# Attention products in four column strips, and a slots stage that hands its buffers to the combine stage

### What is the reference?

```python
q = _rope(proj(Wq, bq)); k = _rope(proj(Wk, bk)); v = proj(Wv, bv)
scores = jnp.einsum('bhqd,bhkd->bhqk', q, k) / jnp.sqrt(HEAD_DIM)
attn = jax.nn.softmax(scores, axis=-1)
ctx = jnp.einsum('bhqk,bhkd->bhqd', attn, v)
return ctx @ Wo + bo
...
logits = jnp.einsum('bmd,dnp->bmnp', x, phi)
dispatch = jax.nn.softmax(logits, axis=0)
combine = jax.nn.softmax(logits.reshape(bsz, m, n * p), axis=-1)
slots = jnp.einsum('bmd,bmnp->bnpd', x, dispatch)
y = jnp.einsum('bnpd,nde->bnpe', slots, W) + b[None, :, None, :]
out = jnp.einsum('bnpd,bmnp->bmd', y, combine)
```

### What was edited?

In `attend`, each score, transposed-score and projection product over 128 output columns becomes four products over 32 columns each, one for each strip of the array, with the same moving operand. In the slots stage, the last chunk is taken out of the loop and makes no wrapped logits, weights or biases; a new class holds buffers that both stages share, `ident` and, in the space of `xT`, the first four logits tiles and two expert-output tiles. The slots stage issues those loads at its end and makes the first two maxima and exponentials. The combine stage loads only the last sixteenth of the first expert-output tile and what comes later.

```diff
+    STRIPS = P // 32
...
-                        ins = pe.matmul(bank[:, q, :], QT[n % NB][0:ROWS, h, t * P:(t + 1) * P],
-                                        KT[n % NB][0:ROWS, h, q * 512:(q + 1) * 512], start=True, stop=True)
+                        for w in range(STRIPS):
+                            ins = pe.matmul(bank[w * 32:(w + 1) * 32, q, :],
+                                            QT[n % NB][0:ROWS, h, t * P + w * 32:t * P + (w + 1) * 32],
+                                            KT[n % NB][0:ROWS, h, q * 512:(q + 1) * 512], start=True, stop=True)
...
-                        ins = pe.matmul(flat[:, t * D:(t + 1) * D], num[:, k, (u * TT + t) * P:(u * TT + t + 1) * P],
-                                        wo[:, k, :], start=k == 0, stop=k == KD - 1)
+                        for w in range(STRIPS):
+                            at = (u * TT + t) * P + w * 32
+                            ins = pe.matmul(flat[w * 32:(w + 1) * 32, t * D:(t + 1) * D], num[:, k, at:at + 32], wo[:, k, :],
+                                            start=k == 0, stop=k == KD - 1)
...
-                    pe.matmul(sT[:, at % 3, :], KT[g % NB][:, h, kt * P:(kt + 1) * P],
-                              QT[g % NB][:, h, step // 4 * 512:(step // 4 + 1) * 512], start=True, stop=True
-                              ).then_inc(st_done, 1)
+                    for w in range(STRIPS):
+                        ins = pe.matmul(sT[w * 32:(w + 1) * 32, at % 3, :],
+                                        KT[g % NB][:, h, kt * P + w * 32:kt * P + (w + 1) * 32],
+                                        QT[g % NB][:, h, step // 4 * 512:(step // 4 + 1) * 512], start=True, stop=True)
+                    ins.then_inc(st_done, 1)
...
+class Handed:
+    def __init__(self, st):
+        self.big = st.sb("big", [P, KD * B * T])
+        self.ident = st.sb("ident", [P, P])
+        self.nmx = [st.sb(f"nmx{j}", [P, 1]) for j in range(4)]
+        self.sm = [st.sb(f"sm{j}", [P, 1]) for j in range(4)]
...
+        quarter = KD * B * T // 4
+        self.ex = [self.big[:, j * NP:(j + 1) * NP] for j in range(4)]
+        self.y = [self.big[:, (2 + j) * quarter:(3 + j) * quarter].rearrange("p (k d) -> p k d", d=D) for j in range(2)]
...
-                with sp.Fori(0, CH) as c:
+                with sp.Fori(0, CH - 1) as c:
...
+                sp.wait_ge(logits, FLOOR + CH * NT)
+                logits_ahead(0)
+                logits_ahead(1)
+                sp.wait_ge(stored, FLOOR + 16 * (CH - 1))
+                sp.dma_start(hand.y[0][:, 0:CH - 1, :], y_d[0, 0:(CH - 1) * P, :].rearrange("(k p) d -> p k d", p=P)
+                             ).then_inc(hand.y_in[0], 16)
+                logits_ahead(2)
+                logits_ahead(3)
...
-                        token_logits(c if m < NT - AHEAD else (c + 1) % CH, (m + AHEAD) % NT)
+                        if m < NT - AHEAD:
+                            token_logits(c, m + AHEAD)
+                        elif not last:
+                            token_logits(c + 1, m + AHEAD - NT)
...
+                combine_ahead(0)
                 slots_out(CH - 1)
+                combine_ahead(1)
...
+                for n in range(2):
+                    dve.wait_ge(hand.l_in[n], 16)
+                    dve.tensor_reduce(hand.nmx[n][:], hand.ex[n], AX.X, ALU.max, negate=True).then_inc(hand.premaxed, 1)
...
-                logits_in(0)
-                sp.dma_start(ident[:], ident_d).then_inc(c_in, 16)
                 slots_in(0)
-                for n in range(1, NL):
-                    logits_in(n)
                 residual_in(0)
+                slots_in(1)
                 residual_in(1)
-                slots_in(1)
```

More of the change, by code:

```diff
@@ L2516, in _, with soft_slots @@
                         value_weight(p + 1)
-def soft_slots(nc, xn_d, xnT_d, phi, W_d, b_d, y_d, lg_d):
+class Handed:
[4 more added lines that the diff above has]
+        self.sm = [st.sb(f"sm{j}", [P, 1]) for j in range(4)]
+        self.ident_in = st.pool_dma_sem("ident_in")
+        self.l_in = [st.pool_dma_sem(f"l_in{j}") for j in range(4)]
+        self.y_in = [st.pool_dma_sem(f"y_in{j}") for j in range(2)]
+        self.premaxed = st.pool_dma_sem("premaxed")
+        quarter = KD * B * T // 4
+        self.ex = [self.big[:, j * NP:(j + 1) * NP] for j in range(4)]
+        self.y = [self.big[:, (2 + j) * quarter:(3 + j) * quarter].rearrange("p (k d) -> p k d", d=D) for j in range(2)]
+def soft_slots(nc, hand, xn_d, xnT_d, phi, W_d, b_d, y_d, lg_d, ident_d):
     CH = NP // P
@@ L2530, in soft_slots @@
         xn = st.sb("xn", [P, TILES, D])
-        xT = st.sb("xT", [P, KD, B * T])
+        xT = hand.big[:].rearrange("p (k t) -> p k t", k=KD)
         ph = st.sb("phi", [P, KD, NP])
@@ L2584, in _ @@
                 tokens(PAIRS - 1)
+                sp.dma_start(hand.ident[:], ident_d).then_inc(hand.ident_in, 16)
                 def weights(c):
@@ L2597, in _, with logits_ahead @@
                 biases(0)
-                with sp.Fori(0, CH) as c:
+                with sp.Fori(0, CH - 1) as c:
                     sp.wait_ge(y_made, FLOOR + (c * 2 + 2))
-                    weights((c + 1) % CH)
+                    weights(c + 1)
                     sp.wait_ge(y_ready, FLOOR + (c * 2 + 2))
                     sp.dma_start(y_d[:, bass.ds(c * P, P), :].rearrange("b p d -> p b d"), y[:]).then_inc(stored, 16)
-                    biases((c + 1) % CH)
+                    biases(c + 1)
+                def logits_ahead(n):
+                    u = (CH - 1) * NT + n
+                    sp.wait_ge(raw_stored[u % 3], FLOOR + 16 * (u // 3 + 1))
+                    sp.dma_start(hand.ex[n], lg_d[n * P:(n + 1) * P, :]).then_inc(hand.l_in[n], 16)
+                sp.wait_ge(logits, FLOOR + CH * NT)
[6 more added lines that the diff above has]
+                logits_ahead(3)
+                sp.wait_ge(y_ready, FLOOR + CH * 2)
+                sp.dma_start(y_d[:, (CH - 1) * P:CH * P, :].rearrange("b p d -> p b d"), y[:]).then_inc(stored, 16)
                 sp.wait_ge(stored, FLOOR + 16 * CH)
-                sp.wait_ge(w_in, FLOOR + 64 * (CH + 1))
-                sp.wait_ge(bias_in, FLOOR + 64 * (CH + 1))
             @block.gpsimd
@@ L2636, in through_experts @@
                     for h in range(2):
-                        if read is not None:
-                            pe.wait_ge(lp_read, FLOOR + (read + h))
+                        pe.wait_ge(lp_read, FLOOR + (read + h))
                         for b in range(HB):
@@ L2645, in through_experts, with turn @@
                         ins.then_inc(y_made, 1)
-                def turn(c, first):
+                def turn(c, first, last=False):
                     for m in range(NT):
                         u = c * NT + m
-                        pe.wait_ge(lp_read, FLOOR + (u + 1))
+                        if not last or m < NT - AHEAD:
+                            pe.wait_ge(lp_read, FLOOR + (u + 1))
                         if m in (1, 2) and not first:
@@ L2678, in _ @@
                 turn(0, True)
-                with pe.Fori(1, CH) as c:
+                with pe.Fori(1, CH - 1) as c:
                     turn(c, False)
+                turn(CH - 1, False, True)
                 pe.wait_ge(slT_ready, FLOOR + CH * 4)
-                through_experts(CH - 1, None)
+                through_experts(CH - 1, CH * NT - 1)
             @block.scalar
@@ L2719, in _, with combine_ahead @@
                 store(CH * NT - 1)
+                def combine_ahead(n):
+                    act.wait_ge(hand.premaxed, n + 1)
+                    act.activation(hand.ex[n], hand.ex[n], ACT.Exp, bias=hand.nmx[n][:, 0:1], accum_out=hand.sm[n][:, 0:1])
+                combine_ahead(0)
                 slots_out(CH - 1)
+                combine_ahead(1)
                 for j in range(3):
@@ L2760, in _, with soft_combine @@
                     turn(c, False)
+                for n in range(2):
+                    dve.wait_ge(hand.l_in[n], 16)
+                    dve.tensor_reduce(hand.nmx[n][:], hand.ex[n], AX.X, ALU.max, negate=True).then_inc(hand.premaxed, 1)
                 for h in range(2):
                     add_bias(CH - 1, h)
-def soft_combine(nc, lg_d, y_d, ident_d, x_d, out_d):
+def soft_combine(nc, hand, lg_d, y_d, x_d, out_d):
     SK = NP // P
@@ L2776, in soft_combine @@
     with Stage(nc, "cb") as st:
-        ident = st.sb("ident", [P, P])
-        y = [st.sb(f"y{j}", [P, SK, D]) for j in range(2)]
-        ex = [st.sb(f"ex{j}", [P, NP]) for j in range(NL)]
+        ident, y, ex, nmx, sm, l_in, y_in = hand.ident, hand.y, hand.ex, hand.nmx, hand.sm, hand.l_in, hand.y_in
         exT = [st.sb(f"exT{j}", [P, SK, P]) for j in range(2)]
-        nmx = [st.sb(f"nmx{j}", [P, 1]) for j in range(NL)]
-        sm = [st.sb(f"sm{j}", [P, 1]) for j in range(NL)]
         rs = [st.sb(f"rs{j}", [P, 1]) for j in range(2)]
@@ L2786, in soft_combine @@
```

(32 more changed lines are left out.)

### Where does the old version spend its time?

The page is one execution under the profiler, slowest core; times in us unless marked ns, Lnnn a source line. Parts: engine busy times, 40 slices in busy tenths (PEclk is TensorE's granted clock), DMA queues, the critical chain, the costliest instruction groups (busy, mean ns, idle before and its releaser), DMA issues. The chain is left out here.

```text
span 4976.5 us, 71029 instructions
## 1 busy us (share of the span) xinstructions
PE 4645.0 (93%) x28088; PEld 3030.4 (61%) x28088; DVE 3272.6 (66%) x3874; ACT 2205.3 (44%) x3585; POOL 1147.6 (23%) x854
## 2 busy tenths in 40 slices
PE   8699999999999996999996999949999999979999
PEld 5322333333333323888885455539999999968888
DVE  7588877888888880372222899956766676634443
ACT  3157777777676763222221555512222222223333
POOL 3512321313223111454442000003333333300000
PEclk9889999999999998999998999969999999989999
DMA  5634453443534325344343122156455454555553
GB/s 180 149 59 56 85 96 62 83 79 74 96 57 81 64 52 167 68 86 87 82 89 103 51 68 85 63 172 140 99 102 100 100 103 99 102 172 190 183 187 110
DMA packets 431475, 507.68 MB, mean 102 GB/s; under 512 B 29312, under 2 KB 362368, under 8 KB 422784
## 3 DMA queue, kind: packets, MB, share of 16 engines
q1 hardware_dynamic: 273536, 403.75, 30.7%
q10 hardware_dynamic: 133120, 67.12, 8.1%
q0 software_dynamic: 24576, 33.57, 4.2%
HBM read 251.43 MB, written 202.57 MB: 91 GB/s over the span
## 5 line engine op out<-in xcount | busy, mean ns | idle before, releaser
L967 DVE TENSOR_REDUCE att_nmx<-att_s 128x1 f32<-128x1024 f32 x1024 | 1207.7, 1217 | 250.1 <-PE att_s L795 248.7
L944 ACT ACTIVATE att_pt<-att_sT 128x512 f32<-128x512 f32 x2048 | 1078.8, 606 | 492.0 <-PE att_sT L847 491.1
L795 PE MATMUL att_s<-att_KT,att_QT 96*128 96x512 bf16 x2048 | 790.2, 392 | 73.4 <-DMA att_KT<-att_hi 40.2
L847 PE MATMUL att_sT<-att_QT,att_KT 128*128 128x512 bf16 x2048 | 782.2, 385 | 5.4 <-ACT att_pt L944 4.9
L2618 POOL TENSOR_TENSOR sl_lg<-sl_lg,sl_sm 128x512 f32<-128x512 f32 x256 | 319.7, 1270 | 1323.0 <-DVE sl_sm L2756 1323.0
L847 PEld LDWEIGHTS att_sT<-att_QT,att_KT 128*128 128x128 bf16 x2048 | 199.0, 98 | 628.3 <-ACT att_pt L944 463.8
L861 PE MATMUL att_o<-att_pt,att_va 128*32 128x512 f32 x4096 | 550.9, 610 | 0.0
L2629 PE MATMUL sl_lp<-sl_phi,sl_xT 128*128 (+1 forms) x4160 | 491.7, 277 | 33.6 <-DMA sl_xT<-xnT 23.8
L2629 PEld LDWEIGHTS sl_lp<-sl_phi,sl_xT 128*128 128x128 f32 x4160 | 479.1, 193 | 40.6 <-issue 38.9
L2869 PE MATMUL cb_op<-cb_y,cb_exT 128*128 128x256 f32 x2048 | 485.1, 380 | 0.0
L2667 PE MATMUL sl_acc<-sl_lg,sl_xn 128*128 128x128 f32 x4096 | 478.3, 275 | 0.0
(11 more groups left out here) (309 smaller groups left out, 5994.4 us busy)
## 6 DMA issues: line engine op xcount, KB each, us to landing
lg<-sl_raw ACTq DMA_DIRECT2D x128, 512.0 KB
cb_ex<-lg SPq DMA_DIRECT2D x64, 1024.0 KB, 5.2
sl_w<-in_L_ffn_W SPq DMA_DIRECT2D x68, 256.0 KB
qk<-qkv_turned SPq DMA_DIRECT2D x64, 256.0 KB, 3.0
att_qin<-qk SPq DMA_DIRECT2D x64, 256.0 KB, 8.8
y<-sl_y SPq DMA_DIRECT2D x16, 1024.0 KB
cb_y<-y SPq DMA_DIRECT2D x8, 2048.0 KB, 8.7
att_QT<-att_hi SPq DMA_DIRECT2D x96, 128.0 KB, 4.4
```

The lines of the kernel that those rows point to most:

```text
L795: ins = pe.matmul(bank[:, q, :], QT[n % NB][0:ROWS, h, t * P:(t + 1) * P], KT[n % NB][0:ROWS, h, q * 512:(q + 1) * 512], start=True, stop= ...
L847: pe.matmul(sT[:, at % 3, :], KT[g % NB][:, h, kt * P:(kt + 1) * P], QT[g % NB][:, h, step // 4 * 512:(step // 4 + 1) * 512], start=True, ...
L944: act.activation(pt[:, step % 2, h, c, :], sT[:, at % 3, :], ACT.Exp, scale=HD ** -0.5).then_inc(exp_done, 1)
L967: dve.tensor_reduce(nmx[n % 2][:, t, h:h + 1], s[i % 2][:].rearrange("p c k -> p (c k)"), AX.X, ALU.max, negate=True).then_inc(freed, 1)
```

### How long did it take before?

| what | value |
|---|---|
| median of three runs | 4975.18 us (4972.47 to 4975.21) |
| profiled execution | 4978.38 us, span 4976.5 us |
| TensorE matmuls, busy | 4645.0 us, 93% |
| VectorE busy | 3272.6 us, 66% |
| ScalarE busy | 2205.3 us, 44% |
| transposed scores (L847) | 2048, the first at 285.1 us, the last at 1909.5 us |
| 600 to 1000 us: TensorE, VectorE, ScalarE busy | 395.96, 321.81, 288.23 of 400 us |
| 1400 to 1800 us: TensorE, VectorE, ScalarE busy | 387.12, 349.12, 277.08 of 400 us |

### What happened to the run time?

Run time went down by 1.8%.

The changed kernel takes 4881.27 us (median of four runs, 4879.2 to 4887.22) against 4974.91 us before (4972.47 to 4975.21): the ratio is 0.9818, 95% interval 0.9803 to 0.9832, 93.6 us less. The profiled execution of the changed kernel took 4887.22 us, with a span of 4885.4 us, so 91.1 us of the difference can be laid out between the two traces.

A forecast was written before the change was run, and what follows sets the result against it. The prediction took TensorE to set the pace of ordinary attention rounds. Savings of 70 us in attention and some 24 us at the end of the slots stage, from 4974.91 us, gave 4880 us, range 4815 to 4945.

The forecast's parts named there:

- TensorE sets the pace of an ordinary round: Attention: TensorE's products fill the 2.85 us round and end last; VectorE's two row maxima take 2.36 us, some 0.5 us slack.
- The time around the value products is the cost of changing shape: Attention: 0.24 us a round is lost switching between full shape and strips, and goes with all three product kinds in strips.
- The value products alone: Attention: their two passes over 512 columns, without the way in and out, estimated at some 0.85 us a round.
- the array emptying: Attention: the prediction's reading of the 0.24 us a round, as the array emptying when it changes between full shape and strips.
- Four strips cost what one full product costs: Attention: at 55 ns each, as for the expert products, four strip products take 0.22 us, like one full product.
- 60% of the 123 us: Attention: of at most 123 us over 512 rounds, 60% counted, 70 us, as part of the stage waits for VectorE and ScalarE.
- The end of the slots stage: Two wrapped logits groups of 3.6 us leave TensorE's path and a 22.6 us wait shrinks to about 10: some 24 us.

### Why the prediction held, and which steps were off

The forecast was 4880 us, from 70 us in attention and 24 us at the end of the slots stage. Measured were 4881 us. The main cause is the one that was named: TensorE no longer changes between the full array and column strips around the value products (the attention products that are in strips anyway). The trace gives 0.25 us less in each ordinary attention round (2.85 to 2.60 us), and attention 64.5 us less.

**TensorE sets the pace of an ordinary round: right.** An ordinary round is eight score products and the value products of four heads. With TensorE's part shortened by 0.25 us the whole round became 0.25 us shorter, and VectorE's wait in it fell from 0.49 to 0.25 us.

**The time around the value products is the cost of changing shape: right, and tested in both directions.** With the scores alone at full width and the transposed scores in strips, so that the shape changes eight times a round, products started 0.32 to 0.34 us apart where they start 0.22 us apart in one shape, the round took 3.49 us and the kernel 5214.9 us (one run). With the products in halves of 64 columns beside value products of 32, the round was back at 2.86 us and the kernel at 4958 us, against 4948 us with full-width attention and the same end of the slots stage. So a change costs about 0.11 us each way, between 128 and 32 columns and between 64 and 32. It is not the change between bf16 and fp32 products, which is still there in the changed kernel. The value products alone were put at 0.85 us; in one shape with their neighbours they take 0.86. The Trainium skill says in "TensorEngine Tiling (Array Packing)", section "Key Properties", that changing the tiling mode, and not just the tile, drains the TensorE. These traces agree that a change costs time: 0.31 us in place of 0.22 on the way into the value products and 1.00 in place of 0.86 on the way out.

The prediction read this time as the array emptying. What the traces show is that the weight load does not run ahead across a change: before, the load for the value products and the products themselves start together (1103.02 us), and in strips the load starts 0.22 us earlier than they do. One load lasts 0.10 to 0.11 us, about the price of a change. Whether the array also has to empty, no run separates.

**Four strips cost what one full product costs: right.** Their starts stayed 0.22 us apart with four times the instructions.

**60% of the 123 us (512 rounds x 0.24 us) arrive: the size was off, 64.5 us, 52%.** The share was a guess (60% of 123 is 74, and 70 was put into the sum), and its ground was partly misread. The mean round of 3.17 us against 2.85 was taken as waiting for VectorE and ScalarE. But with VectorE's maxima cut to half rows the full-width attention still took 1566 us, 3.06 us a round: most of the excess is TensorE's own products outside the rounds (projection, gate, transposes), and 58 us of 1624 came from whole maxima. What did take away the saving is VectorE: 99 us of the changed kernel's attention go when its maxima are halved, 41 us more than at full width. What the changed kernel's rounds of scores and value products alone take beyond their median of 2.61 us, 74.5 us in all, lies in the rounds in which, or just before which, VectorE has other work than the maxima. With half maxima the strips are worth 108 us of the kernel's time (4778 against 4886 us), with whole ones 67 us (4881 against 4948).

Some 18 us are left between 123 and the 105 us that attention itself gains with half maxima. By the starts in these two traces only 4 us of them lie in the rounds that hold projection, gate or transposes too, so the full-width transposes and gate products, which now change shape against strips, are not the main part. The other 14 us lie in the rounds of scores and value products alone; their cause stays open. ScalarE, named in the prediction beside VectorE, may be part of it. More of the saving is not seen with it: the idle time of the transposed-score products that it ended is 4.9 us before and after.

**The end of the slots stage: right in kind, low in size.** 24 us were forecast. The trace shows 8.1 us less up to the last chunk's expert products (two groups of logits that are no longer made again, of 3.6 us each, were counted) and 20.4 us less from there to the first combine product (about 17 were counted): 28.5 us. The wait of 22.63 us for the first exponential became 8.35 us, where about 10 us were forecast for it and the wait behind it, and that second wait, of 6.21 us, is gone. With the two waits at their full 28.8 us the forecast's own terms add up to 26 us and not 24. Full-width attention with only this part kept took 4948 us, by the ratio 26 us less than before (17 to 34).

The two misses of about 5 us have opposite signs and cancel: that the sum came within 1 us of the measured time is luck, and the mechanism is what held.

### What carries over to other kernels?

Where products of two array shapes alternate, look at the starts around each change: what they lose against the spacing inside a run of one shape is the price, and a product that fills the array could here be cut into strips to match its neighbours at no cost in spacing (0.22 us either way). Count the changes of shape, not the strips: against the kernel with all scores at full width, cutting only one of two alternating products cost 266 us (5214.9 against 4948.4) where cutting both saved 67. Don't take the engine that a wait is put down to for its cause without a look at where the wait stands: 392 of the 464 us put down to ScalarE before the change stood at the change of shape, behind the value products. And before multiplying a saving per round by the rounds, halve the work of the engine that has the least slack, as here VectorE with 0.49 us a round: that shows how much of the saving it will take. Rounds in which that engine has other work use up the slack first.

### What did the runs show of the hardware?

A change between shapes cost 0.09 us into the value products and 0.14 us out of them, and 0.10 to 0.12 us each way between bf16 products; two widths of strips count as two shapes (64 beside 32 columns: 0.31 and 1.00 us again). A change of the rows in use alone cost nothing: products over 96 and over 128 rows, all in strips of 32 columns, alternated 0.22 us apart. Four strips of one product ran together: in the rounds shown four records span 0.39 to 0.43 us where one full-width record lasts 0.38. The Trainium skill's "TensorE: Matmul & The Clock Gate", section "Measured speedup vs the span model", gives about 4 ns for each further tile, an estimate of 0.39 us for four from the 0.38 us of one; the trace agrees within 0.04 us. The weight load of a strip lasts 97 ns, as long as that of the full width (98 ns), and yet four of them a product did not stretch the 0.22 us: the loads of four strips overlap, four records within 0.13 us. The experts stage, which no kernel here changes, took 738.3 to 745.1 us between its first and last gate products from run to run, so a difference of 5 us in a single trace is not the change's.
